# Loading the next head's first keys from the middle of the last unit

**Profile.** The page is one execution under the profiler, slowest core; times in us unless marked ns, Lnnn a source line. Parts: engine busy times, 40 slices in busy tenths (PEclk is TensorE's granted clock), DMA queues, the critical chain, the costliest instruction groups (busy, mean ns, idle before and its releaser), DMA issues.

```text
span 519.8 us, 11046 instructions
## 1 busy us (share of the span) xinstructions
PE 498.5 (96%) x4462; PEld 282.7 (54%) x4462; DVE 347.1 (67%) x456; ACT 341.2 (66%) x582; POOL 128.3 (25%) x129
## 2 busy tenths in 40 slices
PE   7999999999999999999999998999999999969996
PEld 7787888888885433333433333343333333317885
DVE  6566375284244579697768796677896787965554
ACT  3532242332415989898988996898997898981320
POOL 1570000000202230314232213322133213054440
PEclk9899999999999999999999999999999999998999
DMA  7890230420594377369665567855675353763542
GB/s 233 314 338 8 95 109 1 136 65 1 181 213 140 54 153 162 62 132 195 120 130 122 102 131 161 147 108 112 122 151 122 61 98 59 130 165 122 182 164 100
DMA packets 32036, 67.60 MB, mean 130 GB/s; under 512 B 3825, under 2 KB 10993, under 8 KB 30449
## 3 DMA queue, kind: packets, MB, share of 16 engines
q1 hardware_dynamic: 23920, 44.87, 29.2%
q0 software_dynamic: 8064, 22.02, 24.5%
HBM read 29.92 MB, written 14.94 MB: 86 GB/s over the span
## 4 chain that ended last, share of the span: by engine, by line
PE 68%; DVE 14%; ACT 7%; DMA 6%; POOL 2%; issue 2%; SPq 0%; DVEq 0%; ACTq 0%
PE banks L808 15%; PE banks L885 15%; DVE acc L1172 11%; PE banks L740 11%; PE banks L757 10%; PE banks L937 9%; ACT prob L669 6%; DMA prob<-prob 5%; PE banks L905 3%; PE banks L710 2%; DMA g_all<-in_wq 2%; POOL y_s0l L588 1%; PE banks L900 1%; PE banks L726 1%; DVE meanvar L987 1%
## 5 line engine op out<-in xcount | busy, mean ns | idle before, releaser
L669 ACT ACTIVATE prob<-banks 128x512 f32<-128x512 f32 (+3 forms) x432 | 262.9, 791 | 33.5 <-PE banks L808 33.5
L1172 DVE TENSOR_TENSOR acc<-acc,prob 128x2048 f32<-128x2048 f32 (+2 forms) x88 | 164.0, 1864 | 11.4 <-POOL prob L574 1.2
L885 PE MATMUL banks<-prob,v_all 128*32 128x512 f32 (+3 forms) x1280 | 146.2, 539 | 0.2 <-POOL prob L574 0.2
L808 PEld LDWEIGHTS banks<-q_stack,k_stack 32*128 32x128 f32 x1920 | 80.8, 183 | 113.0 <-ACT prob L669 91.9
L808 PE MATMUL banks<-q_stack,k_stack 32*128 32x512 f32 (+3 forms) x1920 | 141.7, 390 | 0.5 <-ACT prob L669 0.4
L574 POOL TENSOR_SCALAR_AFFINE_SELECT prob<-prob 128x512 f32<-128x512 f32 x64 | 56.9, 908 | 148.3 <-ACT prob L669 148.3
L1172 DVE TENSOR_TENSOR acc<-prob 128x2048 f32<-128x2048 f32 (+1 forms) x16 | 34.5, 2158 | 31.4 <-ACT prob L669 31.4
L885 PEld LDWEIGHTS banks<-prob,v_all 128*32 128x32 f32 x1280 | 27.1, 108 | 50.1 <-ACT prob L669 36.2
L565 POOL DMA_DIRECT2D prob<-prob x24 | 25.9, 1078 | 83.8 <-ACT prob L669 54.6
L1179 DVE STREAM_TRANSPOSE sumT<-banks 128x512 f32<-128x512 f32 x16 | 11.5, 717 | 23.9 <-PE banks L905 23.9
L1204 DVE TENSOR_TENSOR o_st<-banks,g_all 128x512 f32<-128x512 f32 x16 | 11.1, 692 | 23.0 <-PE banks L937 23.0
(11 more groups left out here) (145 smaller groups left out, 609.6 us busy)
## 6 DMA issues: line engine op xcount, KB each, us to landing
prob<-prob POOLq DMA_DIRECT2D x12, 1024.0 KB, 8.0
prob<-prob POOLq DMA_DIRECT2D x12, 768.0 KB, 7.2
k_stack<-k_scr SPq DMA_DIRECT2D x64, 128.0 KB, 5.6
q_stack<-q_scr SPq DMA_DIRECT2D x32, 256.0 KB, 5.7
x_re<-in_x SPq DMA_DIRECT2D x4, 1024.0 KB, 6.4
out<-o_st SPq DMA_DIRECT2D x16, 256.0 KB, 2.0
x_all<-in_x SPq DMA_DIRECT2D x3, 1024.0 KB, 14.0
x_all<-in_x SPq DMA_DIRECT2D x4, 256.0 KB, 3.6
```

The costliest lines, as they stand in the source:

```text
L669: a(prob[slot_of[m]][:, g0:g1, c:TB], banks[:, b:b + g1 - g0, c:TB], ACT.Exp, scale=SCALE).then_inc(S["exp_done"], 1)
L808: return mm_(to, k_stack[rows, k_slot, s, col:col + P], q_stack[rows, q_slot, m, q0:TB], start=start, stop=stop, skip_group_check=True)
L885: last = mm_(y_bank[g * D:(g + 1) * D, q0:TB], v_all[:, i, h * D:(h + 1) * D], p[:, g, c0:c0 + TB - q0], start=(i == 0), stop=last_of_unit(k))
L1172: v.tensor_tensor(to[:, :, q0:TB], before[:, :, q0:TB], p[:, :, c0:c0 + TB - q0], ALU.add).then_inc(S["added"], 1)
```

**Starting point.**

| what | value |
|---|---|
| time, median of 3 | 520.17 us (518.07 to 521.07) |
| profiled execution | 521.31 us, span 519.8 us |
| PE busy | 498.5 us (96%) |
| DVE busy | 347.1 us (67%) |
| ACT busy | 341.2 us (66%) |
| POOL busy | 128.3 us (25%) |
| PE waiting at L900 for a merge (after 205 us) | 6.9 us, 4 times, longest 4.3 us |

**Computes.**

```python
q = (x @ Wq).reshape(b, t, KV, G, D)      # KV=4, G=4, D=32
k = (x @ Wk).reshape(b, t, KV, D)
v = (x @ Wv).reshape(b, t, KV, D)
scores = jnp.einsum('bqhgd,bkhd->bhgqk', q, k) * scale
scores = jnp.where(causal_mask, scores, -jnp.inf)
w = jax.nn.softmax(scores, axis=-1)
y = jnp.einsum('bhgqk,bkhd->bqhgd', w, v)
...
x = x + (y @ Wo) * silu(ffn(xn))
```

**Patch.** Before it issues the eight loads of a head's first half of keys (heads 1 to 3), the queue now also waits for scores of the previous head's last unit, the one of fifteen rounds. `round_of[...]` is the number of that unit's first round, and `scored` goes up by `G` with every round, so `G * (first + 8)` means that the unit's rounds 0 to 7 are scored. Everything behind these loads in the queue, the queries of units 0 and 1 of the new head among it, is issued after them.

```diff
                     if n >= NQ:
                         scored_to((n - NQ) // NB, (n - NQ) % NB)
                     if h and j == 0:
+                        sp.wait_ge(S["scored"], G * (round_of[steps.index((h - 1, NB - 1, 0))] + 8))
                         load_k(h, 0, k_loaded[2 * h % NK])
                     if h or j >= AHEAD:
                         load_q(h, j, q_loaded[j])
```

**After the run.** Change in run time: +4.7%.

The changed kernel took 544.54 us (median of 4; 543.81 to 546.51) beside 520.62 us for the kernel before: a ratio of 1.0474, with a 95% interval of 1.0426 to 1.0522. That is 24 us slower, far above the forecast of 523.0 us and outside its range. The span of the profiled execution went from 519.8 to 542.1 us.

The account below looks back on a forecast made before the run. The prediction took TensorE to bound the kernel. Late queries and slowed merges, overlapping, were to add about 1 us at each of three head boundaries, 3 us over a no-loss 520.2 us, giving 523.0 us, range 519.3 to 527.5.

Parts of the forecast that it names:

- What bounds the kernel: Whole kernel: TensorE bounds it, busy 96% of the span; key and query loads cost it nothing before the change.
- The late queries: At a head boundary: first queries issued about 374.6 us, landing 380.3 to 384.5, wanted at 382.68; slack falls to about 2 us.
- The merges hand on their delay: End of a head's last unit: third merge issued just as the second is done; TensorE already waited 0.41 us for it.
- A second merge slowed by 1 us passes that on: Same place: the second merge's delay of 1 us reaches TensorE's wait for the third, partly hidden by the new head's late start.
- The forecast's own terms: Three boundaries between heads: both costs together about 1 us each, 3 us in all, at worst some 2.5 us each; 520.2 without loss.

**Why the prediction was wrong.**

The main cause is the order of issue at the end of a head's last unit (the 2048 queries of a head are handled in four units of 512). The moved keys and queries delay the second of three chained weight transfers (line 565, which adds one weight tile to another; called merges) by 0.9 to 3.3 us: it lands in 10.0 to 11.3 us instead of 7.6 to 9.1. The third cannot be issued before that, and so is issued 0.4 to 1.7 us behind the new head's queries of unit 2 instead of 1.0 to 2.1 us ahead of them. Its data then wait, and it lands in 11.3 to 14.6 us instead of 8.1 to 8.9. Of these 12.4 us over three boundaries about half lie ahead of its first packet, which moved within 3.6 us of the issue instead of 1.5; the other half, 4.5 us of it at the first boundary, came while it moved beside loads. TensorE waits for it 5.5 to 9.0 us at each of three boundaries instead of at most 1.65, and goes on at half clock. The proof is the kernel before with the third transfer alone held back by about 2 us, behind these queries: 543.98 us beside 521.03, as slow as the change.

- *What bounds the kernel.* The forecast said TensorE, with key and query loads fully hidden before. That held.
- *The late queries.* It put the slack of the new head's queries at about 2 us, gone if they were slowed. They landed in 8.7 to 10.7 us, near the longest that it had reckoned with, but the eight key issues took 3.9 us and not 6.2, so they were in time but for 1.2 us in the whole kernel. This cost was there and small.
- *The merges hand on their delay.* It said that the third is issued as the second is done, and that TensorE was already waiting. That is how it ran: the third was issued 0.56 to 0.60 us after the second had landed. The second merge was indeed slowed, mostly by more than the 1 us reckoned: 3.3, 0.9 and 2.6 us.
- *The step that failed.* "A second merge slowed by 1 us passes that on" took the third merge to be as long as before, only later. A late start put it behind loads that it used to precede, and it became 2.9 to 6.5 us longer. With the queries of unit 2 and the second half of the keys issued later, so that the third merge is first again, the changed kernel took 525.64 us, a ratio of 1.012 (1.004 to 1.019), 4.6 us of loss: that is near the cost that the forecast had put on the change (3 us), and the other 19 us or so are the step that it lacked, with most of the half clock that follows from it.
- *The clock.* It was left out. After the long waits the granted clock was 0.50 (1.2 GHz) while the sums ran, and 4.4 us went there over three boundaries. After the waits of 1.65 and 0.41 us in the kernel before the sums ran at 1.00. The Trainium skill, "TensorE: Matmul & The Clock Gate", section "What's actually happening", says that the throttled clock is the default and activity releases it; the trace agrees, 0.50 behind the idle stretch and 1.00 again once scores ran.
- *Size.* Of the 22.3 us between the spans, 18.35 are longer waits for the third merge, 4.4 half clock and 1.2 late queries, less 1.8 us by which the stretch ahead of the first boundary was shorter. (The forecast's own terms, 3 us and at worst three times 2.5 us on top of 520.2, add up to 523.2 and 527.7; it wrote 523.0 and 527.5, which changes nothing here.)

Not every size is settled: with the keys alone held to the middle of the last unit, the loss was 3.8%, with the queries alone 1.4% (0.5 to 2.4%), each enough to delay the second merge. With the second half of the keys alone issued later, 539.15 us, some 5 us of the loss went, so these keys have a share; the queries of unit 2 were not moved alone. Why a transfer gets no turn at first was not tried.

**What to carry to other kernels.**

Look for serial chains of transfers that end in a wait of the busiest engine, and for what other queues issue within a microsecond or two of each link. A small delay of one link can turn the order of issue and cost several times itself. Here the same loads held to the start of the unit, ahead of its first merge, cost 0.4% (0.1 to 0.7) and not 4.7%; where a late load is wanted, place it by the chain's gaps and not by the slack of its own reader.

**What the runs showed of the hardware.**

Here a transfer issued second did not share at once. In the 3.1 us after the changed kernel issued the last merge of head 2, the loads' queue moved 257 packets and the merge none. It held the other way too: in the kernel before, from the issue of the queries behind that merge (381.88 us) to 386.7, the merge moved 112 packets and the loads 9. Later in a merge both go side by side; the changed kernel from 322 to 324 us:

```profile
q0 software_dynamic: 42, 0.34, 82.4%
q1 hardware_dynamic: 44, 0.13, 18.2%
```

The two queues move nearly as many packets, but those of the merge take 0.63 us each (82.4% of 16 engines for 2 us over 42) and those of the loads 0.13 us. So in such a stretch a merge has most of the engines' time. That did not always keep it quick: at the first boundary of the changed kernel it landed 11.1 us after its first packet, where it had taken 6.6 before. The Trainium skill, "DMA: Bandwidth & Descriptors", section "Queues, rings and completion order", says that an engine goes round-robin between the queues that have work, packet by packet. The 42 packets to 44 of these two rows agree with that. From 1.5 to 3.5 us after the issue of the changed kernel's last merge of head 2 (399.4 to 401.4 us), when a merge that was first was moving, 179 packets of the loads moved and none of the merge's; that is not one to one, and the measurement decides. Whether the merge's queue had work by then no run shows.
